# A three-stage attention layer kernel: one block instead of three, with named waits at the borders and early first loads

## The chip, the cores and the metric

The kernel runs on one core of a Trainium2 chip. The time is the device time of one execution in microseconds (us), and the median of three runs is taken. A core has five instruction streams: TensorE (PE) for matrix products and transposes, VectorE (DVE), ScalarE (ACT), GpSimd (POOL), and SyncE (SP), which here issues every DMA transfer. The streams meet only through semaphores: an instruction can raise one when it is done, and another stream can wait until it has reached a count.

## The reference

One transformer layer over x of 4 x 2048 tokens of 256 numbers, all in float32, with 16 heads of 16 numbers and blocks of 64 tokens:

```
q, k, v = x @ Wq + bq, x @ Wk + bk, x @ Wv + bv           # per head: 32 blocks of 64 tokens
block 0 of the queries sees all 2048 keys; block i sees the keys of blocks i-1, i, i+1
a = softmax(q k^T / 4) v ;  x1 = layernorm(x + a @ Wo + bo)
fp4(z): blocks of 16 along the last axis, scaled by max|z|/6 and rounded to {0, .5, 1, 1.5, 2, 3, 4, 6}
h = silu(fp4(x1) @ fp4(w_gate)^T) * (fp4(x1) @ fp4(w_up)^T)          # 704 wide
out = layernorm(x1 + fp4(h) @ fp4(w_down)^T)
```

## The kernel before

The work is in three functions, called one after the other, and each opens a block of its own (`nc.Block()`, lines 268, 547 and 1083). A block hands each engine its stream. Where one block ends and the next begins, every engine passes a barrier that waits for all five.

**project** takes 16 tiles of 512 tokens. PE transposes the tile (line 397), multiplies it with the weights of q and k (line 410) and of v (line 418). ACT and DVE take the results out of PSUM and split the numbers of q and k into a high and a low part. SP writes them to the DRAM buffers `parts` (line 331) and `v_scr` (line 343). At step 12 SP already loads the queries, keys and values of the first head group, and POOL prepares two of three head buffers and copies (spreads) the queries of group 0 into the layout `qs`. SP ends the stage with waits for all stores, since group loads of the next stage read what they wrote.

**attend** takes 32 head groups (two heads of one batch entry each), with three head buffers in rotation. For a group PE first makes 20 units of scores in `max_ps` (lines 686, 690), of which DVE takes row maxima (lines 924, 932); PE turns the maxima (line 772), DVE splits them into `m_hi` and `m_lo`, and SP copies them into the queries (line 612), so that the second round of scores (`exp_ps`, line 701) comes out with the maximum subtracted. ACT exponentiates, PE multiplies with the values (line 718) and turns the result (line 765), DVE divides (line 953), and SP stores it in the DRAM buffer `attn_scr` (line 616). The maxima of a group are made while the group before it is exponentiated; 8 of the 20 units are made even one group earlier. At the start POOL clears the third head buffer (`zero_buffer`, line 165) and spreads the queries of group 1 (line 205), then ACT copies the marks of buffer 0 into it (lines 878, 879), and only then may SP load group 2 (`load_q(2, 2)`). In the last group SP loads the quantised weights, PE turns them (line 781), and ACT and DVE leave them split in the buffer `wide`.

**finish** takes 64 tiles of 128 tokens in a software pipeline of 12 depths: in one step each engine works on several tiles of different age. SP loads the attention output of tile n (`a_in`, line 1117) and x (`x_in`, line 1121), each into two buffers; a load waits until the buffer is free. PE transposes `a_in` (line 1151) and the quantised x1 (line 1155), multiplies with Wo and with the weights of the feed-forward part (lines 1137 to 1139); POOL adds the bias to `x_in` (line 1269), takes square roots of the variance and does part of the rounding; the sum with `x_in` is DVE's (line 1359). SP copies the normed x1 aside (`x1_kept`, line 1124) and stores the output (line 1127). SP's stream is in program order, so a wait in it holds every transfer behind it.

What sets the order is the code as written, with `run_steps` laying out the steps of a pipeline: the first `fill` steps and the last `lag` steps unrolled, and a hardware loop between them.

## Time and profile before

| | us |
|---|---|
| median of the 3 runs | 1378.79 (1377.94 to 1381.85) |
| the profiled execution | 1370.48 |
| its span, first to last instruction | 1368.4 |
| PE busy | 1282.7 (94%) |
| DVE busy | 1022.2 (75%) |
| ACT busy | 758.5 (55%) |
| POOL busy | 653.6 (48%) |
| mean granted clock of PE | 0.966 |

The profile shows one execution. Its page gives the busy time of each engine, and 40 slices of the span with the busy share of each engine in tenths. PE's row is nines nearly throughout and shows three soft spots: the first slices, the slices around 200 us and those around 820 us. The last two are the borders between the stages. A granted clock of 1.00 is TensorE at 2.4 GHz, 0.50 is 1.2 GHz. Times in the views count from the start of the span; "SPq" is the issue of a transfer by SP, and its landing is when its semaphore is complete.

### The profile page before, as it was taken

The page shows a single profiled execution, that of the slowest core. Times are in us where ns is not written, and L with a number is a line of the kernel's source. Part 1 is how long each engine was busy: PE and PEld are TensorE (multiplying, and loading weights), DVE is VectorE, ACT ScalarE, POOL GpSimd, SP SyncE. Part 2 cuts the span into 40 slices and gives each one's busy share as a digit, 9 for nine tenths or more (in the row PEclk, how much of TensorE's full clock was granted, in tenths as well). Part 3 has the DMA queues.
Part 4 walks back from the last instruction along what each step waited for, and adds up shares of the span by engine and source line. Part 5 has one row for each costly group of instructions (what it writes and reads, how often), then busy time and mean ns, then how long its engine had stood idle before and what let it go on. Part 6 is the DMA issues. An engine that isn't in the chain of part 4 may idle for free. (4 is left out here: it accounts for less than half of the span.)

```text
span 1368.4 us, 34733 instructions
## 1 busy us (share of the span) xinstructions
PE 1282.7 (94%) x11332; PEld 1070.0 (78%) x11332; DVE 1022.2 (75%) x2073; ACT 758.5 (55%) x1138; POOL 653.6 (48%) x729
## 2 busy tenths in 40 slices
PE   6989769999999999999999976899999999999997
PEld 5877657777777777777777754798898889899886
DVE  4975346666666666666766624999999999999996
ACT  3333214565655556565655653666666666666663
POOL 9257112222221122222211005898888888888874
PEclk9999886999999999999999996999999999999999
DMA  7999998788888888888888224222222223222200
GB/s 244 314 315 317 261 274 105 112 121 119 120 118 114 124 123 112 118 121 117 119 119 114 49 89 93 48 74 69 62 70 70 62 67 73 63 62 71 65 32 28
DMA packets 182529, 162.38 MB, mean 119 GB/s; under 512 B 86608, under 2 KB 154832, under 8 KB 176336
## 3 DMA queue, kind: packets, MB, share of 16 engines
q1 hardware_dynamic: 182480, 161.75, 58.7%
q8 instruction: 28, 0.46, 0.1%
q14 instruction: 21, 0.17, 0.0%
HBM read 90.18 MB, written 61.54 MB: 111 GB/s over the span
## 5 line engine op out<-in xcount | busy, mean ns | idle before, releaser
L868 ACT ACTIVATE at_prob<-at_exp_ps 128x1024 f32<-128x1024 f32 x320 | 310.5, 1022 | 191.4 <-PE at_exp_ps L701 191.4
L924 DVE TENSOR_REDUCE at_mx<-at_max_ps 128x2 f32<-128x384 f32 x480 | 248.8, 550 | 115.0 <-PE at_max_ps L686 113.0
L205 POOL CAST at_qs<-at_q_in 64x2048 fp32r<-64x2048 f32 x64 | 121.1, 1892 | 444.8 <-PE at_exp_ps L701 404.1
L701 PE MATMUL at_exp_ps<-at_qs,at_ks 128*128 128x128 f32 (+2 forms) x1056 | 208.0, 336 | 1.9 <-DMA at_qs<-at_m_lo 1.9
L686 PEld LDWEIGHTS at_max_ps<-at_ks,at_qs 128*128 128x128 f32 x992 | 153.4, 197 | 60.2 <-issue 22.9
L718 PE MATMUL at_o_ps<-at_prob,at_vals 128*17 128x64 f32 (+3 forms) x4608 | 199.8, 286 | 0.0
L686 PE MATMUL at_max_ps<-at_ks,at_qs 128*128 128x192 f32 (+1 forms) x992 | 188.5, 297 | 11.6 <-PEq L243 9.2
L701 PEld LDWEIGHTS at_exp_ps<-at_qs,at_ks 128*128 128x128 f32 x1056 | 154.3, 196 | 14.7 <-DMA at_qs<-at_m_lo 2.2
L718 PEld LDWEIGHTS at_o_ps<-at_prob,at_vals 128*17 128x17 f32 x4608 | 123.4, 98 | 47.4 <-issue 20.0
L1137 PE MATMUL fi_gu_ps<-wide,fi_ax_hi 128*128 128x512 f32 (+1 forms) x384 | 144.9, 377 | 1.8 <-DVE fi_h L1323 1.8
L1241 ACT ACTIVATE fi_hs<-fi_hn 128x704 f32<-128x704 f32 x64 | 50.8, 794 | 171.1 <-DVE fi_hn L1345 171.1
L1138 PE MATMUL fi_gu_ps<-wide,fi_ax_lo 128*128 128x512 f32 (+1 forms) x384 | 144.6, 377 | 0.0
L1139 PE MATMUL fi_gu_ps<-wide,fi_ax_hi 128*128 128x512 f32 (+1 forms) x384 | 144.4, 376 | 0.0
L1272 POOL TENSOR_TENSOR fi_hd<-fi_hc,fi_hd 128x704 f32<-128x704 bf16 x64 | 99.2, 1550 | 50.6 <-DVE fi_hd L1319 50.6
L932 DVE TENSOR_REDUCE at_mx<-at_max_ps 128x1 f32<-128x512 f32 x128 | 88.1, 689 | 42.0 <-PE at_max_ps L690 39.1
L1137 PE MATMUL fi_wd_ps<-wide,fi_hT_hi 128*128 128x256 f32 x384 | 108.8, 283 | 1.6 <-DVE fi_res L1361 0.9
L1138 PE MATMUL fi_wd_ps<-wide,fi_hT_lo 128*128 128x256 f32 x384 | 108.0, 281 | 0.0
L1139 PE MATMUL fi_wd_ps<-wide,fi_hT_hi 128*128 128x256 f32 x384 | 107.9, 281 | 0.0
L1275 POOL TENSOR_TENSOR fi_hq<-fi_hd,fi_h_max 128x704 f32<-128x704 f32 x64 | 89.1, 1392 | 9.1
L1137 PEld LDWEIGHTS fi_gu_ps<-wide,fi_ax_hi 128*128 128x128 f32 x384 | 72.3, 188 | 14.0 <-issue 2.0
L1138 PEld LDWEIGHTS fi_gu_ps<-wide,fi_ax_lo 128*128 128x128 f32 x384 | 72.2, 188 | 11.9
L1139 PEld LDWEIGHTS fi_gu_ps<-wide,fi_ax_hi 128*128 128x128 f32 x384 | 72.2, 188 | 11.8
(137 smaller groups left out, 2790.0 us busy)
## 6 DMA issues: line engine op xcount, KB each, us to landing
parts<-wide SPq DMA_DIRECT2D x64, 512.0 KB, 5.4
at_q_in<-parts SPq DMA_DIRECT2D x192, 128.0 KB, 8.0
at_ks<-parts SPq DMA_DIRECT2D x192, 128.0 KB, 4.8
v_scr<-pr_v_out SPq DMA_DIRECT2D x32, 272.0 KB, 6.6
at_vals<-v_scr SPq DMA_DIRECT2D x64, 136.0 KB, 7.9
fi_x_kept<-fi_x SPq DMA_DIRECT2D x64, 136.0 KB, 2.1
pr_x_in<-in_L_attn_x_dram SPq DMA_DIRECT2D x16, 512.0 KB, 7.1
attn_scr<-at_attn SPq DMA_DIRECT2D x64, 128.0 KB, 6.3
```

What stands on the lines that cost most here:

```text
L205: pool.tensor_copy(heads.qs[buf][rows, :, j], heads.q_in[buf][rows].rearrange("p (b i) -> p b i", i=BLK)).then_inc(heads.q_spread, 1)
L686: last = pe.matmul(out[:, i * WIN:i * WIN + n], q[:, qb].rearrange("p j i -> p (j i)"), k[:, qb * BLK:qb * BLK + n], start=True, stop=True)
L701: return pe.matmul(exp_ps[u % 2][:, at:at + n * P], k[:, t * P:(t + 1) * P], q[:, first:first + n].rearrange("p b j i -> p (b j i)"), star ...
L718: return pe.matmul(o_ps[quad:quad + VC, dst * BLK:(dst + src.stop - src.start) * BLK], vals[buf][:, t, j], blocks[:, u, src, j], start=fir ...
L868: act.activation(prob[:, u], exp_ps[u % 2][:], ACT.Exp, scale=SCALE).then_inc(exp_done, 1)
L924: dve.tensor_reduce(mx[buf][:, 2 * w + 1:2 * w + 3], max_ps[v % 2][:, 0:2 * WIN].rearrange("p (i k) -> p i k", i=2), AX.X, ALU.max).then_i ...
L932: dve.tensor_reduce(mx[buf][:, at:at + 1], max_ps[v % 2][:], AX.X, ALU.max).then_inc(max_taken, 1)
L1137: pe.matmul(dst, lh, rh, start=first, stop=False)
L1138: pe.matmul(dst, ll, rh, start=False, stop=False)
L1139: return pe.matmul(dst, lh, rl, start=False, stop=last_)
L1272: pool.tensor_tensor(hd[:, t.odd], hc[:, t.odd], hd[:, t.odd], ALU.subtract).then_inc(hg_done, 1)
L1275: pool.tensor_tensor(blocks(hq[:, t.odd, 0:FF]), blocks(hd[:, t.odd]), each_of_block(h_max[:, t.odd]), ALU.mult).then_inc(hq_done, 1)
```

## The change

The three stages share one block, and the barriers at the two borders are gone. In their place each engine waits, at the start of its part of a stage, for what it needs of the stage before: `project` returns `all_stored`, `psum_read` and `sbuf_free`, and `attend` returns `buffers_read`, `weights_made` and `normalised`. The buffers that are used on both sides of a border (`mx`, `m_hi`, `m_lo`, `attn`, `rsum`, and `a_in`, `x_in`, `bob` of the last stage) are laid out so that they overlap nothing of the other stage. SP loads `bob`, two tiles of `x_in` and four tiles of `a_in` in the last head group; `a_in` has four buffers instead of two. In the last stage SP's stream runs two steps further ahead of its two stores. The memsets at the start of `finish` wait for one another.

```diff
@@ run_steps @@
+    bounds = (fill // unroll, steps // unroll) if by_turn else (fill // 2, steps // 2, unroll // 2)
+    with eng.Fori(*bounds) as i:
+        pair = i * (unroll // 2) if by_turn else i
@@ new @@
+A_BUFS, X_BUFS = 4, 2
+def load_attention(sp, ahead, attn_scr, t, n):
+    a_t = attn_scr.rearrange("b g p t r -> b t p g r")
+    sp.dma_start(ahead.a_in[:, t.quarter].rearrange("p (g r) -> p g r", g=HG), a_t[n // PAIRS, n % PAIRS]
+                 ).then_inc(ahead.a_loaded[t.quarter], 16)
+def load_input(sp, ahead, x, t):
+    sp.dma_start(ahead.x_in[:, t.odd], x.rearrange("b (t p) d -> (b t) p d", p=P)[t.n]
+                 ).then_inc(ahead.x_loaded[t.odd], 16)
@@ project, SP @@
             run_steps(sp, TILES, 2, step, peel=LOAD_AT + 1)
-            sp.wait_ge(w_stored, 16 * 3)
-            for i in range(2):
-                sp.wait_ge(stored[i], 16 * STORES * TILES // 2)
@@ project, end @@
+        def all_stored(eng):
+            eng.wait_ge(w_stored, 16 * 3)
+            for i in range(2):
+                eng.wait_ge(stored[i], 16 * STORES * TILES // 2)
+        def psum_read(eng):
+            eng.wait_ge(lo_done, QK * TILES)
+            eng.wait_ge(v_added, SUB * TILES)
+        def sbuf_free(eng):
+            eng.wait_ge(v_done, TILES)
+            psum_read(eng)
+            all_stored(eng)
@@ attend, SP @@
+            def load_ahead():
+                sp.dma_start(ahead.bob[:], bo.rearrange("(o d) -> o d", o=1).broadcast_to([P, D])).then_inc(ahead.bias_in, 16)
+                for n in range(X_BUFS):
+                    load_input(sp, ahead, x, Tile(0, n))
+                for c in range(CH):
+                    sp.wait_ge(attn_out[c], 16 * HG)
+                for n in range(A_BUFS):
+                    load_attention(sp, ahead, attn_scr, Tile(0, n), n)
             load_v(1, 1)
+            projected.all_stored(sp)
             maxima(0, 0)
             load_q(2, 2)
@@
                     load_weights()
+                    load_ahead()
@@ attend, POOL @@
+            projected.sbuf_free(pool)
+            pool.wait_ge(q_spread, GH)
             zero_buffer(pool, heads, BUFS - 1)
@@ attend, PE @@
             for v in range(MAXES):
                 max_unit(0, 0, 0, v)
+            projected.psum_read(pe)
             turn_maxima(0, 0)
@@ attend, ACT @@
+            projected.sbuf_free(act)
             act.wait_ge(preset[BUFS - 1], ZEROED)
@@ attend, DVE @@
+            projected.psum_read(dve)
             dve.memset(o_ps[:], 0.0).then_inc(o_zeroed, 1)
...
             for v in range(EARLY):
                 take_max(1, 1, v)
+            projected.sbuf_free(dve)
@@ attend, end @@
+        def buffers_read(eng):
+            eng.wait_ge(oT_done, GROUPS * CH)
+            eng.wait_ge(exp_done, GROUPS * UNITS)
@@ finish, SP @@
-            sp.dma_start(bob[:], bo.rearrange("(o d) -> o d", o=1).broadcast_to([P, D])).then_inc(bias_in, 16)
             def step(at):
-                if t := at(0):
-                    wait(sp, axT_done, t.n - 1)
-                    sp.dma_start(a_in[:, t.odd].rearrange("p (g r) -> p g r", g=HG),
-                                 a_t[t.n // PAIRS, t.n % PAIRS]).then_inc(a_loaded[t.odd], 16)
-                if t := at(1):
+                if (t := at(0)) and not (isinstance(t.n, int) and t.n < A_BUFS):
+                    sp.wait_ge(axT_done, t.n - A_BUFS + 1)
+                    load_attention(sp, ahead, attn_scr, t, t.n)
+                if (t := at(3)) and not (isinstance(t.n, int) and t.n < X_BUFS):
                     wait_from(sp, ln1, t, 2, LN, 1)
-                    sp.dma_start(x_in[:, t.odd], x_t[t.n]).then_inc(x_loaded[t.odd], 16)
-                if t := at(3):
+                    load_input(sp, ahead, x, t)
+                if t := at(5):
                     sp.wait_ge(x1_done, t.n + 1)
                     sp.dma_start(x1_kept[:, t.n], x1[:, t.odd]).then_inc(kept[t.odd], 16)
-                if t := at(LAG + 1):
+                if t := at(LAG + 3):
                     sp.wait_ge(y_done, t.n + 1)
                     sp.dma_start(out_t[t.n], y_out[:, t.odd]).then_inc(stored[t.odd], 16)
-            run_steps(sp, TILES, LAG + 1, step)
+            run_steps(sp, TILES, LAG + 3, step, 4, by_turn=True)
@@ finish, PE; ACT has buffers_read, DVE has buffers_read and normalised @@
+            attended.buffers_read(pe)
+            attended.weights_made(pe)
             pe.wait_ge(preset, PRESETS)
@@ finish, POOL @@
-            pool.memset(x1[:, :, :, QB:], LEAST).then_inc(preset, 1)
...
+            attended.buffers_read(pool)
+            for n, (dst, value) in enumerate(((x1[:, :, :, QB:], LEAST), (h[:, :, :, QB:], LEAST),
+                                              (hq[:, :, FF:], 0.0), (half[:], -0.5), (eps[:], EPS))):
+                wait(pool, preset, n)
+                pool.memset(dst, value).then_inc(preset, 1)
```

How the change moves instructions shows best on SP and POOL. SP at the border of project and attend, before (the branch is the end of project's block, `barrier_..._release` its barrier; `at_q_in<-parts` are the queries of group 1, `at_m_hi` the maxima of group 0):

```order
L343 DMA v_scr<-pr_v_out 64x8x136
L243 UNCONDITIONAL_BRANCH [waits pr_stored1,pr_stored0,pr_w_stored]
L584 UNCONDITIONAL_BRANCH [waits barrier_Pool_Activation_PE_DVE_SP_release]
L214 DMA at_q_in<-parts 16x2048 [waits at_preset1]
L214 DMA at_q_in<-parts 16x2048 x5
L223 DMA at_ks<-parts 16x2048 x6
L612 DMA at_qs<-at_m_hi 1x32x64 [waits at_m_split]
```

and now:

```order
L399 DMA v_scr<-pr_v_out 64x8x136
L652 UNCONDITIONAL_BRANCH
L271 DMA at_q_in<-parts 16x2048 [waits at_preset1]
L271 DMA at_q_in<-parts 16x2048 x5
L280 DMA at_ks<-parts 16x2048 x6
L690 DMA at_qs<-at_m_hi 1x32x64 [waits pr_stored1,at_m_split,pr_stored0,pr_w_stored]
```

The wait for the stores stands now behind the loads of group 1. On POOL, at the same border, it stands before the clearing of the third head buffer:

```order
L222 MEMSET at_q_in 128x2048 [waits pr_stored0,pr_w_stored,pr_stored1,pr_v_added,at_q_spread,pr_lo_done,pr_v_done]
L222 MEMSET at_vals 128x578 [waits at_preset2]
L222 MEMSET at_ks 128x2176 [waits at_preset2]
L222 MEMSET at_qs 128x4096 [waits at_preset2]
L262 CAST at_qs<-at_q_in 64x32x64 [waits at_q_spread,at_q_loaded1,at_preset2]
```

SP in the last head group and at the border of attend and finish, before:

```order
L604 DMA at_q_in<-in_L_attn_Wo_dram 128x2x256
L616 DMA attn_scr<-at_attn 256x1x128 [waits at_normed] x4
L517 UNCONDITIONAL_BRANCH [waits at_attn_out1,at_attn_out0]
L1110 UNCONDITIONAL_BRANCH [waits barrier_Pool_Activation_PE_DVE_SP_release]
L1112 DMA fi_bob<-in_L_attn_bo_dram 128x256
L1117 DMA fi_a_in<-attn_scr 128x8x32 x2
L1121 DMA fi_x_in<-in_L_attn_x_dram 128x256
L1117 DMA fi_a_in<-attn_scr 128x8x32 [waits fi_axT_done]
```

and now:

```order
L672 DMA at_q_in<-in_L_attn_Wo_dram 128x2x256
L676 DMA at_bob<-in_L_attn_bo_dram 128x256
L196 DMA at_x_in<-in_L_attn_x_dram 128x256 x2
L190 DMA at_a_in<-attn_scr 128x8x32 [waits at_attn_out1,at_attn_out0]
L190 DMA at_a_in<-attn_scr 128x8x32 x3
L694 DMA attn_scr<-at_attn 256x1x128 [waits at_normed] x4
L1205 UNCONDITIONAL_BRANCH [waits at_attn_out1,at_attn_out0]
L190 DMA at_a_in<-attn_scr 128x8x32 [waits fi_axT_done] x2
L196 DMA at_x_in<-in_L_attn_x_dram 128x256 [waits fi_ln1]
L1217 DMA fi_x_kept<-fi_x 128x272 [waits fi_x1_done]
```

Seven loads have moved ahead of the last four stores of the attention output; SP still waits for these stores before the next loads.

## Rows read from the trace of the kernel before

**Rows 1.** Waits, 187 to 240 us: engine, tile, line, releaser: us, times, longest

```profile
PE at_max_ps L686 <- PEq L243: 9.2, 1, 9.2
```

**Rows 2.** Waits, 815 to 850 us

```profile
PE fi_ax_ps L1151 <- DMA fi_a_in<-attn_scr: 11.2, 3, 7.8
```

**Rows 3.** Stage windows: us, busy us (instructions) by engine, clock, DMA share, GB/s

```profile
221.00:231.00 10.00, 9.78 (x57) 0.50 1.04 120
246.00:249.00 3.00, 3.00 (x32) 0.50 1.13 131
819.00:822.00 3.00, 0.00 (x0) 1.00 0.15 44
846.00:852.00 6.00, 6.00 (x23) 0.67 0.51 115
880.00:1330.00 450.00, 448.75 (x2937) 404.19 (x2936) 441.07 (x901) 294.10 (x567) 380.15 (x509) 1.00 0.25 65
```

**Rows 4.** Waits of all engines, 880 to 1330 us

```profile
PE fi_ax_ps L1155 <- POOL fi_xq L1299: 1.2, 4, 0.4
```

**Rows 5.** Timeline, first border: start, length, engine, instruction [idle before, releaser]

```profile
192.51 1.40 SPq L343 DMA_DIRECT2D v_scr<-pr_v_out  x1
199.00 1.81 POOL L165 MEMSET at_q_in<- 128x2048 f32 x1 [50.93 <-POOLq L243]
207.56 3.84 POOL L205 CAST at_qs<-at_q_in 64x2048 fp32r<-64x2048 f32 x2 [0.56 <-POOL at_qs L165]
212.55 1.89 ACT L879 CAST at_ks<-at_ks 6x2048 fp32r<-6x2048 f32 x1
214.73 1.14 PE L686 MATMUL at_max_ps<-at_ks,at_qs 128*128 128x192 f32 x4
218.44 2.89 SPq L214 DMA_DIRECT2D at_q_in<-parts  x6
243.95 2.04 PE L701 MATMUL at_exp_ps<-at_qs,at_ks 128*128 128x128 f32 x16 [1.88 <-DMA at_qs<-at_m_lo]
```

**Rows 6.** Transfers by line: KB each, median us to landing (from 193, from 203.9 us)

```profile
v_scr<-pr_v_out SPq DMA_DIRECT2D x1, 272.0 KB, 6.0
at_ks<-parts SPq DMA_DIRECT2D x2, 128.0 KB, 9.5
```

**Rows 7.** DMA traffic in a short window, as Rows 3

```profile
197.00:198.00 1.00, 0.50 0.03 8
```

**Rows 8.** Timeline, second border

```profile
788.89 0.71 SPq L604 DMA_DIRECT2D at_q_in<-in_L_attn_Wo_dram  x1
799.92 20.27 SPq L616 DMA_DIRECT2D attn_scr<-at_attn  x4
818.23 0.66 PE L765 MATMUL at_t_ps<-ident,at_oT 128*128 128x128 f32 x4 [0.71 <-ACT at_oT L873]
822.20 0.15 POOL L1258 MEMSET fi_x<- 128x32 f32 x1 [66.34 <-POOLq L517]
822.25 0.26 POOL L1259 MEMSET fi_h<- 128x88 f32 x1
826.67 0.66 PE L1151 MATMUL fi_ax_ps<-ident,fi_a_in 128*128 128x128 f32 x2 [7.79 <-DMA fi_a_in<-attn_scr]
837.60 0.73 POOL L1269 TENSOR_TENSOR fi_x_in<-fi_x_in,fi_bob 128x256 f32<-128x256 f32 x1 [2.49 <-DMA fi_x_in<-in_L_attn_x_dram]
```

**Rows 9.** The chain that ended last, in order of time: start, length, what

```profile
822.61 3.93 DMA fi_a_in<-attn_scr
829.00 0.21 PE fi_wd_ps L1137
834.54 2.99 DMA fi_x_in<-in_L_attn_x_dram
```

**Rows 10.** Timeline of SP in a step of the last stage

```profile
1002.24 0.33 SPq L1121 DMA_DIRECT2D fi_x_in<-in_L_attn_x_dram  x1
1007.95 0.51 SPq L1124 DMA_DIRECT2D fi_x_kept<-fi_x  x1
```

More of the change, by code:

```diff
@@ L92, in __init__ @@
         self.odd = c % 2
+        self.quarter = c % 4
+        self.turn = pair // 2 + c // 4
 def wait(eng, sem, count):
@@ L149 @@
     q_spread: object
+    mx: list
+    m_parts: list
+@dataclass
+class Attended:
+    buffers_read: object
+    weights_made: object
+    normalised: object
+@dataclass
+class Ahead:
+    a_in: object
+    x_in: object
+    bob: object
+    a_loaded: list
+    x_loaded: list
+    bias_in: object
+    attn: object
+    rsum: object
+    preset: object
+A_BUFS, X_BUFS = 4, 2
+ATTN_CHUNKS = 2
+def load_attention(sp, ahead, attn_scr, t, n):
[5 more added lines that the diff above has]
+                 ).then_inc(ahead.x_loaded[t.odd], 16)
+@dataclass
+class Projected:
+    all_stored: object
+    psum_read: object
+    sbuf_free: object
 def head_buffer(ctx, nc, i):
@@ L1148, in step @@
                 if t := at(0):
-                    pe.wait_ge(a_loaded[t.odd], t.half * 16 + 16)
+                    pe.wait_ge(a_loaded[t.quarter], t.turn * 16 + 16)
                     for c in range(DC):
-                        last = pe.transpose(ax_ps[:, c], a_in[:, t.odd, c * P:(c + 1) * P], ident[:])
+                        last = pe.transpose(ax_ps[:, c], a_in[:, t.quarter, c * P:(c + 1) * P], ident[:])
                 if t := at(XK):
@@ L1304, in _ @@
         def _(dve):
+            attended.buffers_read(dve)
+            attended.normalised(dve)
             def low(dst, turned, hi, hi_done, n, done):
```

75 lines of the change are left out of this document (39 added, 36 removed).

## The prediction

> **What bounds the kernel now.** I read the busy times of the page first, then the waits around the two borders and in the stretches between, then the clock by stretch, and last the timelines of the borders. PE is busy 94% of the span, so what moves the time is a hole in PE that is followed by dense work. In the last stage, from 880 to 1330 us, PE is busy 448.75 of 450 us at full clock [rows 3] and waits for other engines 1.2 us in all [rows 4]. In the head groups its one wait that matters is the 1.88 us before 243.95 [rows 5]. In such stretches every us by which the start moves forward moves the end, and nothing else there gives anything. The holes are at the borders: 9.2 us at the first, where PE waits for the barrier [rows 1], and 11.2 us in three pieces at the second, the longest 7.8 us, where it waits for `a_in` [rows 2]. The change touches both, and the question is for each what is late next.
>
> **First border: what goes.** The last store of v is issued at 192.51 and lands 6.0 us later, at 198.5 [rows 5, 6]. POOL goes on at 199.00 [rows 5], so the barrier itself costs 0.5 us, and the rest of the hole is the wait for the stores. Now PE begins the maxima of group 0 right behind its last product, and DVE takes them once its last sum of v is done, which is by 192.5, since that store waits for it: 6 us earlier. That is not the gain, because group 1 is not ready.
>
> **First border: what is late next.** Group 1 needs its queries spread by POOL, and POOL first clears the third head buffer, which overlaps buffers that project still stores from. So the clearing starts when the stores have landed, at 198.6 instead of 199.00, 0.4 us earlier. The spreading behind it ended at 211.40 (207.56 + 3.84) [rows 5] and ends now at 211.0. The keys of group 1 must be there too: the last ones were issued at about 204 and landed 9.5 us later, at 213.5 [rows 6]. The queue was idle from 197.1 (in the window from 197 its share is 0.03 [rows 7]) until the first loads issued at 199.0 took hold near 200. Now SP issues these loads from 194 on and they follow the stores directly, so they land some 2.8 us earlier, at 210.7. The two coincide. PE started the maxima of group 1 at 214.73 [rows 5] and starts them now at 211.05: 3.7 us earlier.
>
> SP's `load_q(2, 2)` stood behind the maxima of group 0 and was issued at 218.44. These are early now, but the load also waits for ACT's copies of the marks, which end at 214.44 (212.55 + 1.89) [rows 5] and follow POOL's clearing, so 214.0 now: 4.4 us earlier. The transfers of groups 2 and 3 follow it, and behind these stands `m_lo` of group 1, the one PE waited for until 243.95. PE arrives there 3.7 us earlier, the transfers 3.7 to 4.4 us earlier. I take 4.0 us for the first border; from there on PE is dense.
>
> The clock: PE ran at 0.50 from 221 to 231 us and again from 246 to 249 [rows 3]. From 199.00 to 214.73 group 0 took 15.7 us at most, so by 192.5 + 15.7 = 208.2 PE is through with it and then stands until 211. I expect the same low stretch behind this hole and count nothing. At the full level the 10 us would be 5 us shorter and the 3 us another 1.5: the upper bound is 4.0 + 6.5 = 10.5 us. The lower bound is that the stores land later because the loads of group 1 are in the queue too. From 194 to 197.1 there are 3.1 us of store traffic left; shared half and half with the loads it would end 3 us later, and clearing, spreading and copies with it: 4.0 - 3.0 = 1.0 us. No row before shows such a mixture, so I stay at 4.0, which is near the rows of this very place.
>
> A rule of the Trainium skill speaks against the early loads. "DMA: Bandwidth & Descriptors", section "Latency and other measured facts", gives HBM access 0.2 us on average and 2 us at high load, and calls the receipt the largest part of a transfer's fixed cost. Here the last store's packets end at 197.1 and it lands at 198.5 with nothing behind it in the queue, 1.4 us [rows 6, 7]. By that rule the receipt could come up to 1.8 us later with loads behind it, and the border would give 2.2 us instead of 4.0; no row shows the store under that load.
>
> **Second border.** PE's last transposes of attend end at 818.89 (818.23 + 0.66). POOL restarts at 822.20, SP issues `a_in` at 822.61, it takes 3.93 us to 826.54 [rows 9], and PE starts at 826.67 [rows 8]. All of that leaves PE's path, since four tiles of `a_in` are there. What is late next is POOL: it waits for `oT_done`, raised at 818.9, and runs five small memsets, now one after the other, before PE may start. The first two take 0.15 and 0.26 us [rows 8]; at 0.2 us each it is 1.0 us for all. A hand-over through a semaphore is 0.13 us (826.54 to 826.67); four of them are 0.5. So the presets are there at 818.95 + 1.0 + 0.5 = 820.45, and PE starts at 820.55: 6.1 us earlier. PE's other new waits are for things done by then. Bounds: 5.1 us, if a POOL that has stood for 66 us needs 1 us more to get going, and 7.7 us, if nothing but one hand-over lay between 818.89 and PE's start.
>
> Then the pipeline fills. PE does not bound that: the chain leads over x1 of tile 0 to SP, which copies it aside and only then loads `x_in` of tile 3 at 834.54, 2.99 us [rows 9], and POOL adds the bias at 837.60 [rows 8], 10.9 us after PE's start. In SP's new order the copy of tile 0, a load of `a_in` and `x_in` of tile 3 stand in the same sequence, since `x_in` keeps two buffers. So the four `a_in` buffers take away PE's other two waits (11.2 - 7.8 = 3.4 us), but POOL is late there, and I count nothing for them. What may shrink is PE's part of the chain: the clock was still 1.00 from 819 to 822 [rows 3], and PE stands now only 1.7 us, so the six products of the first output projection may cost half of their 0.21 us each [rows 9], 0.6 us; I take 0.5. The upper end is the stretch from 846 to 852 at 0.67 [rows 3], 2 us shorter at 1.00: 2.5 us for the filling, 0 at the lower end.
>
> **What is added.** SP's seven loads in the last group are issued from 789.60 on (788.89 + 0.71). At 0.71 us each that is 5.0 us, until 794.6; the next transfer, a store, waits for DVE until 799.92 [rows 8]. The cover left is 5.3 us; were it gone, a store would be late that nothing on PE waits for now. In the last stage SP runs two steps further ahead of its stores, yet each load stands behind the copy of x1 of the same age, counted in PE's steps. SP's loop has some more register instructions, but in one step SP is free 5.4 us, from 1002.57 (1002.24 + 0.33) to 1007.95 [rows 10]. PE's loop has the same instructions. Nothing for both.
>
> **The sum.** 4.0 + 6.1 + 0.5 = 10.6 us. The profiled execution took 1370.48 us and would take 1359.9. The median of the runs is 8.3 us above it; since the saving is two holes at fixed places, I take it off the median as it is: 1378.8 - 10.6 = 1368.2 us.
>
> **The rivals.** (B) The first border gives little, because stores and loads share the queue, or the keys of group 1 come later than 210.7. For it speaks that keys took 9.5 us to land there [rows 6], against it that the queue was idle for nearly 3 us [rows 7]. Price 3 us: 1371.2. (C) The clock comes back earlier at one of the borders. For it speaks that PE stands 1.7 us instead of 7.8 at the second border and has work from 190 on at the first; against it the hole before 211 and the many short waits while the pipeline fills. It gives 3 to 7 us more: 1361.2 to 1365.2, middle 1363.2. (D) The second border gives nothing that lasts, since SP still waits for the last stores (until about 822) before its next loads, and POOL's chain behind `x_in` comes at the old time. Against it: the load that matters was issued at 834.54 [rows 9], long after that. Then the first border alone stays: 1374.8. (E) Slower: the last stage's step grows. Place: SP's loop with its turn arithmetic, its new order, and PE's wait for one of four `a_in` buffers. PE is dense there, and the loop has 48 steps. To eat 10.6 us a step must grow by 0.22 us; at 0.35 us the kernel comes to 1378.8 - 10.6 + 16.8 = 1385.0. PE's waits of 1.2 us in 450 [rows 4] and SP's 5.4 free us [rows 10] speak against it.
>
> Another rule would cut the gain at both borders: "Runtime: NRT & Kernel Launch", section "Instruction fetch mechanics", says that a taken branch out of the fetched pages forces a fetch. A branch into the next stage's code still stands at each border. By the rows barrier and branch together cost 0.5 us at the first [rows 5, 6]; kept at both, they would leave 9.6 us of the sum.
>
> **How the numbers follow.** A change under 0.3%, 4.1 us, can't be told from none here. The forecast (8 to 13.5 us less, 1365.3 to 1370.8) has a chance of 0.60, B 0.15, C 0.13, D 0.07, E 0.03, and 0.02 is left for what I don't see. Faster: the forecast, B, C and half of D, 0.92; within 0.3%: the other half of D and the rest, 0.05; slower: E, 0.03. The range takes in the forecast, B, and most of C: 1361.5 to 1373.5.
>
> **What would show it.** At the first border: PE's maxima of group 0 from about 192, POOL's clearing at 198.6, PE's first maxima of group 1 at 211, the query load of group 2 at 214.0. Were the clearing after 200, B is right. At the second border: PE's first transposes of `a_in` 1.7 us after its last ones of attend, the bias of tile 3 some 10.4 to 10.9 us behind them, and then PE as dense as before in the last stage, with the same step. The prediction is wrong if PE's dense stretches start at the old times, or if the step has grown.

## The result and the profile after

| | before | after | ratio, 95% |
|---|---|---|---|
| first comparison, median of 5 and 5 runs | 1378.79 (1377.94 to 1381.85) | 1368.63 (1366.0 to 1371.35) | 0.9919 (0.9898 to 0.994) |
| again, median of 11 and 6 runs | 1378.23 (1375.52 to 1382.11) | 1367.58 (1365.27 to 1370.44) | 0.9925 (0.9909 to 0.9941) |

The kernel is 10.2 and 10.7 us faster; 10.6 us were forecast. The profiled execution took 1368.63 us. Its page says that PE is busy 3.7 us longer (1282.7 us before) for the same number of products; its mean granted clock is 0.964, before 0.966:

```profile
span 1366.5 us, 34694 instructions
PE 1286.4 (94%) x11332; PEld 1072.2 (78%) x11332; DVE 1021.9 (75%) x2073; ACT 758.9 (56%) x1138; POOL 657.2 (48%) x729
PEclk9999895999999999999999996999999999999999
```

The soft spots are still there. The waits of PE at the borders have new owners. From 187 to 240 us the 9.2 us behind the barrier [rows 1] are now:

```profile
POOL at_q_in L222 <- DMA v_scr<-pr_v_out: 54.9, 1, 54.9
PE at_max_ps L768 <- POOL at_qs L262: 6.5, 1, 6.5
```

A wait of 2.2 us for DVE's maxima of group 0 comes on top, so PE stands still for 8.7 us here, hardly less than before.

From 815 to 850 us, where `a_in` had held PE for 11.2 us [rows 2]:

```profile
PE fi_ax_ps L1250 <- POOL fi_xq L1395: 5.0, 2, 3.4
PE fi_ax_ps L1246 <- POOL fi_eps L1358: 1.4, 1, 1.4
```

The first of these two waits, for POOL's rounding of x1, was there before too, with 3.2 us.

The timeline of the first border in the kernel after (start, length, engine, instruction, idle before), answering to [rows 5]:

```profile
196.19 2.27 SPq L399 DMA_DIRECT2D v_scr<-pr_v_out  x2
198.51 4.57 SPq L271 DMA_DIRECT2D at_q_in<-parts  x6
205.54 1.81 POOL L222 MEMSET at_q_in<- 128x2048 f32 x1 [54.85 <-DMA v_scr<-pr_v_out]
213.60 3.83 POOL L262 CAST at_qs<-at_q_in 64x2048 fp32r<-64x2048 f32 x2
217.49 1.17 PE L768 MATMUL at_max_ps<-at_ks,at_qs 128*128 128x192 f32 x4 [6.48 <-POOL at_qs L262]
221.09 2.63 SPq L271 DMA_DIRECT2D at_q_in<-parts  x6
246.14 2.66 PE L783 MATMUL at_exp_ps<-at_qs,at_ks 128*128 128x128 f32 x16 [1.87 <-DMA at_qs<-at_m_lo]
```

And of the second, answering to [rows 8]:

```profile
822.25 0.66 PE L847 MATMUL at_t_ps<-ident,at_oT 128*128 128x128 f32 x4 [0.71 <-ACT at_oT L956]
822.97 0.16 POOL L1358 MEMSET fi_x<- 128x32 f32 x1 [62.57 <-PE at_t_ps L847]
823.92 0.10 POOL L1358 MEMSET fi_eps<- 128x1 f32 x1
824.27 0.66 PE L1246 MATMUL fi_ax_ps<-ident,at_a_in 128*128 128x128 f32 x2 [1.36 <-POOL fi_eps L1358]
```

**The stages must be compared piece by piece.** Project has the same work in all kernels here, yet its last sum of v ended anywhere between 191.5 and 197.2 us in the 14 profiles, and in the first one of the kernel before it ended earliest. Its end goes with the time that PE spent at half clock until then: 13.7 us of it in the profiles that end at 191.5 and 193.8 us, 17.1 us in six that end from 193.3 to 195.5, and 20.5 us in six that end from 195.8 to 197.2. Which of the two brings the other about is not shown. Absolute times of two profiles therefore hide the change: 818.89 and 822.91 for the end of attend look like a loss. So I cut each profile at four instructions. The table has, in us: the end of the last sum of v; from there to the exponents of group 1, the ones that wait for `m_lo`; from these to the end of attend's last transposes on PE; from there to the first transposes of `a_in`; from these to the end of the span; and the sum of the four pieces.

| profile | v ends | to group 1's exponents | rest of attend | border 2 | finish | sum |
|---|---|---|---|---|---|---|
| before | 191.54 | 52.41 | 574.94 | 7.78 | 541.73 | 1176.86 |
| before, second | 195.83 | 52.26 | 575.21 | 7.68 | 542.02 | 1177.17 |
| before, third | 195.48 | 53.65 | 576.72 | 7.67 | 541.98 | 1180.02 |
| after | 196.17 | 49.97 | 576.77 | 1.36 | 542.23 | 1170.33 |
| after, second | 193.25 | 49.41 | 577.14 | 1.35 | 542.35 | 1170.25 |
| first border alone | 193.75 | 49.51 | 577.00 | 7.30 | 542.54 | 1176.35 |
| second border alone | 193.85 | 52.32 | 575.19 | 1.36 | 541.48 | 1170.35 |
| one block, late loads | 194.74 | 49.67 | 576.79 | 7.07 | 544.93 | 1178.46 |
| early clearing | 195.77 | 45.62 | 574.58 | 1.36 | 542.27 | 1163.83 |
| stores first | 197.19 | 48.34 | 575.42 | 1.36 | 541.79 | 1166.91 |
| four `x_in` | 194.58 | 48.15 | 575.66 | 1.36 | 540.45 | 1165.62 |
| two `a_in` | 195.45 | 48.95 | 576.89 | 1.36 | 541.95 | 1169.15 |
| early clearing, four `x_in` | 197.16 | 45.27 | 574.92 | 1.36 | 540.99 | 1162.54 |
| early clearing, stores first | 196.74 | 48.65 | 574.43 | 1.35 | 542.23 | 1166.66 |

Before is 1178.0 as a mean of three, after 1170.3 of two: 7.7 us of the 10.2 to 10.7 lie in these pieces. The second border gives 6.35, and the first border, with all that it does to the rest of attend, 1.7 (the two pieces are 628.4 before and 626.65 after). The 1.7 leans on the third profile of the kernel before (630.4): against the first two (627.35 and 627.5) it is 0.7 to 0.8 us. A row of the table is one execution, and a profiled execution can be the fastest or the slowest of its kernel's runs.

### The profile page after: what moved, and what is told of

Its sections match the earlier page's. It is cut to its first block, busy times and chain, and to the rows that moved or that the text cites. A ratio compares the mean times of both kernels' runs of the same rounds, so it can differ in the third digit from the quotient of the medians.

```text
span 1366.5 us, 34694 instructions
## 1 busy us (share of the span) xinstructions
PE 1286.4 (94%) x11332; PEld 1072.2 (78%) x11332; DVE 1021.9 (75%) x2073; ACT 758.9 (56%) x1138; POOL 657.2 (48%) x729
## 4 chain that ended last, share of the span: by engine, by line
PE 76%; DMA 6%; POOL 6%; DVE 4%; issue 3%; SPq 2%; ACT 2%; POOLq 0%; DVEq 0%; ACTq 0%
PE at_o_ps L800 14%; PE at_exp_ps L783 13%; PE at_max_ps L768 10%; PE pr_qk_ps L463 4%; PE fi_gu_ps L1230 4%; PE fi_gu_ps L1232 4%; PE fi_gu_ps L1231 4%; DMA pr_x_in<-in_L_attn_x_dram 3%; PE fi_wd_ps L1230 3%; PE fi_wd_ps L1232 3%; PE fi_wd_ps L1231 3%; PE at_max_ps L772 3%; PE fi_hT_ps L1257 2%; PE at_t_ps L847 2%; PE pr_v_ps L471 2%
## 5 line engine op out<-in xcount | busy, mean ns | idle before, releaser
L768 PE MATMUL at_max_ps<-at_ks,at_qs 128*128 128x192 f32 (+1 forms) x992 | 188.1, 295 | 10.9 <-POOL at_qs L262 6.5
L1230 PEld LDWEIGHTS fi_gu_ps<-wide,fi_ax_hi 128*128 128x128 f32 x384 | 72.6, 189 | 13.7 <-issue 2.0
```

The lines of the kernel that those rows point to most:

```text
L768: last = pe.matmul(out[:, i * WIN:i * WIN + n], q[:, qb].rearrange("p j i -> p (j i)"), k[:, qb * BLK:qb * BLK + n], start=True, stop=True)
L1230: pe.matmul(dst, lh, rh, start=first, stop=False)
```

## The experiments

### The kernel before, again

> The kernel before, once more, for a second profiled execution. In the first pair of profiles project ended 4.6 us later in the changed kernel than before (last sum of v 191.5 against 196.2 us), though nothing in project was changed, and the saving of the two profiled executions is 1.9 us where the medians differ by 10.2. Theory 1 (the length of project varies from run to run by several us): this profile shows a project end other than 191.5 by 2 us or more, and a total near the median of 1378.8. Theory 2 (the change lengthened project, say by the place of buffers): the last sum of v ends within 1 us of 191.5 again. Time: ratio 1.00 within 0.3%.

1376.83 us (12 runs), 0.9991 (0.9979 to 1.0004) of the kernel before in the same comparison, whose median was 1378.28 (18 runs, 1374.6 to 1381.12). So a difference of 1.4 us is none, and single runs of one kernel lie 7 us apart. Its profile is the second line of the table: the pieces repeat within 0.3 us, project's end doesn't, as theory 1 had it.

### Each border alone

First border alone: project and attend in one block, `finish` in a block of its own, which issues its first loads itself.

```diff
-            block = frame.enter_context(nc.Block())
-            projected = project(...)
-            attended = attend(...)
+            with nc.Block() as first:
+                projected = project(...)
+                attended = attend(...)
...
+            block = frame.enter_context(nc.Block())
+            finish(nc, x, bo, attn_scr, out, heads, weights, attended, ahead, frame, block)
@@ attend, SP @@
-                    load_ahead()
@@ finish, SP: bob, a_in 0 and 1, x_in 0 and 1, a_in 2 and 3 are loaded here @@
```

> The change at the first border alone: project and attend share a block, finish has its own behind a barrier and makes its first loads itself (four a_in, two x_in buffers kept). My sum: 4.0 us less than before, 1374.8. Rival (the stores of v share the queue with the loads of group 1, as the first profile of the changed kernel suggests, landing 8.4 instead of 6.0 us after the issue): 1 to 2.5 us less, 1376.3 to 1377.8. If all of the change's 10.2 us sat here, 1368.6.

1371.88 us (7 runs), 0.9959 (0.9945 to 0.9973): 6.4 us less than before. That is more than my 4.0 and more than the rival's 1 to 2.5. The trace says less (below).

Second border alone: project in its own block, with its waits for all stores at the end, as before.

```diff
@@ project, SP @@
+            sp.wait_ge(w_stored, 16 * 3)
+            for i in range(2):
+                sp.wait_ge(stored[i], 16 * STORES * TILES // 2)
@@
+            with nc.Block() as first:
+                projected = project(...)
```

> The change at the second border alone: project ends with its waits for the stores and a barrier, attend and finish share a block and the early loads stay. My sum: 6.6 us less than before, 1372.2. The profiles of before and after put 6.4 us on it. Rival that the second border carries all: 1368.6.

1367.11 us (6 runs), 0.9925 (0.9908 to 0.9941): as fast as the whole change, as the rival had it and 5 us faster than my sum. The pieces of the traces say the same, 1170.35 against 1170.3. The first border is worth 6.4 us by the runs when it is changed alone, and nothing when it comes on top of the second. In the traces it is worth 1.7 alone (1176.35 against 1178.0) and nothing on top. The runs' 6.4 and 11.2 don't add up to 10.4, and I can't say why. So the whole change is shown to be worth no more than its second border, within the runs' interval of 2 to 3 us.

### One block, the first loads of the last stage late

```diff
@@ attend, SP @@
-                    load_ahead()
@@ finish, SP @@
+            sp.dma_start(bob[:], ...)
+            for n in range(2):
+                load_attention(sp, ahead, attn_scr, Tile(0, n), n)
+            for n in range(X_BUFS):
+                load_input(sp, ahead, x, Tile(0, n))
+            for n in range(2, A_BUFS):
+                load_attention(sp, ahead, attn_scr, Tile(0, n), n)
```

> The changed kernel with one block, but the first loads of a_in, x_in and the bias issued by finish, behind the last stores, not in the last head group. The barrier costs 0.4 to 0.5 us there, the transfer of a_in 3.9 us and the wait for the last stores 2.9 us. PE would wait for the load again: its first transposes 7 us behind the last ones of attend instead of 1.4. If the early loads carry the gain: 5 to 6 us slower than the changed kernel, 1374 to 1375. Rival (the barrier carries it, loads are hidden anyway): within 1 us of the changed kernel, 1368.6.

1371.19 us (6 runs, 1365.32 to 1375.17), 0.9944 (0.9923 to 0.9964): 2.6 to 3.6 us slower than the changed kernel, between the 5 to 6 that I expected and the rival's 1. The barrier at the second border is gone here, the loads are where they were, and PE waits as before. The same instruction in the first-border kernel, which has the barrier, and here:

```profile
827.56 0.66 PE L1242 MATMUL fi_ax_ps<-ident,at_a_in 128*128 128x128 f32 x2 [7.30 <-DMA at_a_in<-attn_scr]
```

```profile
828.27 0.66 PE L1242 MATMUL fi_ax_ps<-ident,at_a_in 128*128 128x128 f32 x2 [7.07 <-DMA at_a_in<-attn_scr]
```

Between these two kernels, which differ in the barrier alone, the wait differs by 0.2 us; the kernel before, whose last stage also issues its loads in another order, has 7.7 to 7.8. It is the early loads that take 6 us off this wait (7.07 here, 1.36 in the changed kernel). The finish piece of this profile is 2.4 us longer than that of the first border alone (544.93 against 542.54), 1.8 of it by the transposes of tile 8; its execution was the slowest of the six runs, and the cause wasn't looked for.

### POOL's clearing freed of the stores

The memory of the third head buffer, which POOL clears and ACT copies into, must be free of project's last products (`v_done`) and the reads of its results; what the last stores of v read lies elsewhere. So only what POOL and ACT do after it has to wait for the stores:

```diff
@@ project, end @@
+        def weights_read(eng):
+            eng.wait_ge(v_done, TILES)
+            psum_read(eng)
@@ attend, POOL @@
-            projected.sbuf_free(pool)
+            projected.weights_read(pool)
             pool.wait_ge(q_spread, GH)
             zero_buffer(pool, heads, BUFS - 1)
...
             pool.wait_ge(q_spread, 2 * GH)
+            projected.all_stored(pool)
@@ attend, ACT @@
-            projected.sbuf_free(act)
+            projected.weights_read(act)
...
+            projected.all_stored(act)
```

> The changed kernel, but POOL clears the third head buffer, and ACT copies the marks into it, as soon as the products of v and the readers of the projection's PSUM are done; the wait for the stores stands behind these, ahead of what overlaps stored buffers (POOL's memsets of the weights' buffer, ACT's first exponentials). Theory (POOL's clearing behind the last store is what is late at the first border): the clearing starts 0.1 us after the last sum of v instead of 8.3 to 9.4 us, the maxima of group 1 start when the keys of group 1 are there, some 4 us earlier than in the changed kernel, and the kernel is 3 to 4 us faster than the changed one: 1365. Rival (the group 1 loads themselves, delayed by the shared queue, are just as late): within 1 us of the changed kernel, 1368.6.

1360.38 us (4 runs, 1358.73 to 1362.01), 0.9864 (0.9846 to 0.9882): 7 to 8 us faster than the changed kernel, twice what I expected, and in each of its runs faster than any run of that one. By the pieces it is 6.5 us (1163.83 against 1170.33). Its first border:

```profile
195.98 1.81 POOL L223 MEMSET at_q_in<- 128x2048 f32 x1 [46.32 <-DVE pr_v_out L551]
213.88 2.89 SPq L272 DMA_DIRECT2D at_q_in<-parts  x6
215.32 1.14 PE L774 MATMUL at_max_ps<-at_ks,at_qs 128*128 128x192 f32 x4 [4.71 <-DMA at_ks<-parts]
241.39 1.90 PE L789 MATMUL at_exp_ps<-at_qs,at_ks 128*128 128x128 f32 x16
```

POOL clears 0.21 us behind the last sum of v, instead of 9.4. PE gains less than that in its first maxima of group 1 (19.55 us behind the last sum of v instead of 21.3), since the keys are late now. But SP's load of group 2 comes 6.8 us earlier (18.1 behind instead of 24.9), and the wait for `m_lo` at the exponents of group 1 is gone. With it goes a stretch at half clock. The windows from 247 to 255 us of the kernel after and from 241 to 260 us here (clock third from the end):

```profile
247.00:255.00 8.00, 8.00 (x66) 5.63 (x65) 2.14 (x5) 2.64 (x3) 0.00 (x0) 0.57 1.01 118
```

```profile
241.00:260.00 19.00, 19.00 (x230) 14.88 (x231) 13.01 (x29) 11.31 (x14) 4.68 (x4) 1.00 0.89 129
```

PE was busy throughout both windows. In the kernel after, the 1.87 us of standing still before 246.14 were followed by 7 us at 1.2 GHz. The stretch at half clock at the border itself is shorter too, 30.7 us instead of 34.1 in both profiles after. The second 3 to 4 us, which my theory lacked, are in these two.

### Stores first, then the loads of group 1

```diff
@@ attend, SP @@
+            projected.all_stored(sp)
             load_q(1, 1)
             load_k(1, 1)
             load_v(1, 1)
-            projected.all_stored(sp)
             maxima(0, 0)
```

> The changed kernel, but SP waits for the last stores of project before it issues the loads of group 1, not behind them. Theory (the last store of v lands late, 8.4 instead of 6.0 us after its issue, since the loads share the queue): POOL's clearing comes 6.0 us behind the issue of the last store again, 2 us earlier than in the changed kernel; the keys then land later than the spreading ends, 15 us after the stores, and the first exp units of group 1 come 0 to 1 us later than in the changed kernel: 1369. Rival (something else than the loads makes the store late): the landing stays at 8 us and the kernel loses 4 us, 1372.6.

1363.65 us (5 runs), 0.9891 (0.9873 to 0.9908). No step back, but 4 to 5 us faster than the changed kernel: my theory had the stores right and the time wrong. Its first border:

```profile
204.26 2.66 SPq L271 DMA_DIRECT2D at_q_in<-parts  x6
204.34 1.81 POOL L222 MEMSET at_q_in<- 128x2048 f32 x1 [53.43 <-DMA v_scr<-pr_v_out]
219.04 1.14 PE L768 MATMUL at_max_ps<-at_ks,at_qs 128*128 128x192 f32 x4 [7.01 <-DMA at_ks<-parts]
219.90 3.26 SPq L271 DMA_DIRECT2D at_q_in<-parts  x6
245.53 1.90 PE L783 MATMUL at_exp_ps<-at_qs,at_ks 128*128 128x128 f32 x16
```

The stores land earlier when nothing follows them. The transfers from about 192 us on, of the kernel after and of this one (KB each, median us to landing):

```profile
v_scr<-pr_v_out SPq DMA_DIRECT2D x2, 272.0 KB, 7.3
```

```profile
v_scr<-pr_v_out SPq DMA_DIRECT2D x2, 272.0 KB, 5.7
```

So the clearing starts 7.15 us behind the last sum of v (9.4 after, 7.5 before). PE's first maxima of group 1 are even late, 21.85 us behind it, for want of keys. What counts is further on: the load of group 2 goes out at 22.7 us instead of 24.9, the copies of `m_lo`, which stand behind the transfers of groups 2 and 3, land in 2.7 us (median) instead of 5.6, PE doesn't wait for them, and the clock stays up.

### Four buffers for x, two for the attention output

Four `x_in` buffers, all loaded in the last head group (`x_in[:, t.quarter]`, `X_BUFS = 4`):

```diff
-A_BUFS, X_BUFS = 4, 2
+A_BUFS, X_BUFS = 4, 4
@@ finish, SP @@
-                if (t := at(3)) and not (isinstance(t.n, int) and t.n < X_BUFS):
-                    wait_from(sp, ln1, t, 2, LN, 1)
+                if (t := at(1)) and not (isinstance(t.n, int) and t.n < X_BUFS):
+                    wait_from(sp, ln1, t, X_BUFS, LN, 1)
```

> The changed kernel with four buffers for x_in too, all four loaded in the last head group, and a load of x_in waits only for the tile four before. My step on the filling of the last pipeline says that x_in of tile 3 is its bound, behind the copy of x1 of tile 0, and that four a_in buffers give nothing. Then the bias of tile 3 comes some 2.9 us earlier (POOL's idle time before it in the profile of the changed kernel is 2.85 us), and the kernel takes 2 to 3 us less: 1366. Rival (POOL or PE's products are next at once): less than 0.7 us, 1368.

1367.34 us (6 runs), 0.9917 (0.9901 to 0.9934). The bias of tile 3 comes 7.4 us behind the first transposes instead of 11.1, 3.8 us earlier where I expected 2.9. The finish piece is 540.45 us instead of 542.3, 1.8 us, but the medians differ by only 0.2 to 1.3 us from the changed kernel. In its own profile (1362.23 us) the attend pieces are short as well, which x can't cause.

Two `a_in` buffers, and SP's order of before:

```diff
-A_BUFS, X_BUFS = 4, 2
+A_BUFS, X_BUFS = 2, 2
@@ finish, SP @@
-                if (t := at(3)) and not (isinstance(t.n, int) and t.n < X_BUFS):
+                if (t := at(1)) and not (isinstance(t.n, int) and t.n < X_BUFS):
...
-                if t := at(5):
+                if t := at(3):
                     sp.wait_ge(x1_done, t.n + 1)
...
-            run_steps(sp, TILES, LAG + 3, step, 4, by_turn=True)
+            run_steps(sp, TILES, LAG + 1, step)
```

> The changed kernel with a_in in two buffers again, SP's stream of the last stage in the order of before, and two tiles of a_in and x_in loaded in the last head group. If four a_in buffers give nothing, as my working says: the same time as the changed kernel within 0.7 us, 1368.6, bias of tile 3 still 10.9 us behind the first transposes. Rival (the four buffers carry part of the gain): 2 to 3 us slower, 1371.

1367.01 us (6 runs), 0.9913 (0.9897 to 0.9929), its finish piece 541.95 us. The third and fourth buffer of `a_in` and the new order of SP give nothing and cost nothing.

### The changed kernel, again

> The changed kernel once more, for a second profile. Theory: its places repeat as distances: from the end of the last sum of v to the exponents of group 1 50.0 us (kernel before 52.4), the clearing 8 to 9.5 us behind the last sum of v, from there to the last transposes of attend 576.8 (before 574.9), first transposes of a_in 1.4 behind those (before 7.8). Time 1368.6, ratio 0.992 to the kernel before. Rival: attend's 1.8 us more belong to the one execution, then 575 here and the time nearer 1366.

1367.58 us (6 runs), as in the first table. The pieces repeat: the clearing 9.05 us behind the last sum of v, the exponents of group 1 49.4, the rest of attend 577.1, the border 1.35. Its wait for `m_lo` is shorter, 1.25 us, and so is the dip of the clock behind it, but a later dip is longer (below), so that the sum comes out the same. Attend's longer rest is not of one execution: the rival falls (it is 576.8 to 577.1 in the five profiles with this first border, though the third profile of the kernel before, with a longer dip of the clock, has 576.7 too).

### Early clearing with four x buffers

Both edits shown above.

> The changed kernel with two edits: POOL and ACT clear and copy without waiting for the stores of v (only for the reads of the buffers), and x_in has four buffers. Theory: the first edit is worth 8 us as in its own run, the second about 1 (1367.3 against 1368.6): 1359 to 1360, ratio 0.986. Rival: the profile of the four x_in buffers alone had its end 3 us earlier behind the bias of tile 3, so 1356 to 1357.

1359.04 us (4 runs, 1357.2 to 1361.69), 0.9855 (0.9837 to 0.9873): the fastest kernel here, 19.2 us faster than the kernel before. The rival, 1356 to 1357, falls. Of the gain the two further `x_in` buffers may have 1.3 us (finish 540.99 instead of 542.27); the medians alone don't tell this from nothing.

### Early clearing with stores first

Both edits shown above.

> The changed kernel with POOL's clearing freed of the stores of v, and with SP's wait for these stores ahead of its loads of group 1. Theory: with the clearing freed, nothing on PE's path waits for the stores any more, and the keys of group 1, issued behind the stores, come late instead: PE starts the maxima of group 1 1.5 to 3 us later behind the last sum of v than with the loads first (19.6 us there), and the time is 1361 to 1363 instead of 1360.4. Rival: what cost time was the mixing of loads and stores in the queue itself; then the order is worth something here too, and the time is 1356 to 1359.

1364.23 us (5 runs), 0.9899 (0.9883 to 0.9914), 3.9 us slower than the early clearing alone. The order that helped the changed kernel hurts once POOL doesn't wait for the stores, for then the keys of group 1 are the last thing to come:

```profile
196.95 1.81 POOL L223 MEMSET at_q_in<- 128x2048 f32 x1 [45.99 <-DVE pr_v_out L551]
219.48 1.14 PE L774 MATMUL at_max_ps<-at_ks,at_qs 128*128 128x192 f32 x4 [7.90 <-DMA at_ks<-parts]
```

That is 22.7 us behind the last sum of v against 19.55, as the theory had it; the time is a little above its 1361 to 1363. The rival, that the mixing of loads and stores costs time by itself, falls.

### The kernel before, a third time

> The kernel before once more, for a look at an execution with a mean clock like that of most of its runs (0.959 to 0.963; its two profiles so far had 0.966 and 0.964 and took 1370.5 and 1375.3 us, the median is 1378). Theory: its borders repeat (from the last sum of v to the last transposes of attend 627.4 us, 7.7 from there to the first transposes of a_in), and if the mean clock is 0.963 or less, there is a stretch at 0.50 somewhere that the first two profiles lack, about 8 us long for 0.003 of the mean clock and worth half of that, 4 us. Rival: the stretches are the same and the time lies in project, whose last sum of v ended between 191.5 and 197.2 in the profiles; then it ends after 197 here.

1379.13 us (8 runs); the profiled execution took 1377.45 at a mean clock of 0.962. Both theory and rival had something. Project ended 3.9 us later than in the first profile. And there was a longer stretch at half clock, right behind a longer wait for `m_lo`. The first exponents of group 1 here, and the windows of 20 us from 53 us behind the last sum of v on, of this execution and then of the first profile of the kernel before:

```profile
249.13 3.11 PE L701 MATMUL at_exp_ps<-at_qs,at_ks 128*128 128x128 f32 x16 [2.96 <-DMA at_qs<-at_m_lo]
...
248.48:268.48 20.00, 19.35 (x198) 14.92 (x199) 10.05 (x23) 8.68 (x10) 0.16 (x1) 0.83 0.59 84
```

```profile
244.54:264.54 20.00, 20.00 (x226) 15.32 (x226) 12.20 (x27) 10.78 (x12) 2.54 (x2) 0.91 0.71 103
```

At 0.83 some 6.8 of the 20 us are at half clock, at 0.91 3.6. The piece up to group 1's exponents is 1.2 us longer and the rest of attend 1.8, together 3 us. The first profile of the kernel before, on which the prediction was built, was its fastest execution (1370.48 us; all its other runs took 1372.9 us and more): project ended earlier than in any other profile, and the dip behind the wait was the short one, as in the second profile.

## Why the prediction was right, point by point

**First border: 4.0 us forecast, 3.1 measured to the exponents of group 1 (means of three and two profiles), 1.7 by the end of attend.** The barrier's hole turned into one behind POOL, as said. The failed term is the clearing: forecast 0.4 us earlier, it starts 9.4 and 9.05 us behind the last sum of v instead of 7.5, so 1.6 to 1.9 us later. The last two stores land in 7.3 to 7.5 us (their median) where they had 5.7 to 6.0; the very last one, which POOL waits for, in 8.2 and 7.9 us where it had 6.0 to 6.3 [rows 6]. This was rival B's mechanism, and the run with the stores first shows it: with no load behind them they land in 5.7 us. The other failed step is the premise that the third head buffer overlaps what project still stores from. By the declarations it begins where project's buffers begin and takes 35.6 KB of a partition, and `v_out`, which the last stores read, begins 44.0 KB behind that place. The clearing never had to wait for the stores, and the wait cost 7 to 8 us, as the early clearing shows. The queue, idle from 197 before [rows 7], was full in the kernel after:

```profile
197.00:205.00 8.00, 6.77 (x22) 4.71 (x22) 6.56 (x13) 0.00 (x0) 0.00 (x0) 0.66 1.07 233
```

The Trainium skill's "DMA: Bandwidth & Descriptors", section "Latency and other measured facts" (HBM access 0.2 us on average, 2 us at high load), had led to 2.2 us for this border. The measured amount is near it: 1.5 to 1.7 us more to land for the two stores, some 2 us for the last one, with the loads behind. Whether the receipt or the sharing of the queue takes it, no run here separates.

The next two steps carry the same 2 us: PE's maxima of group 1 come 21.3 and 21.0 us behind the last sum of v instead of 23.2 (forecast 3.7 us earlier, it was 1.9 to 2.2), and the load of group 2 at 24.9 and 24.6 instead of 26.9 (forecast 4.4, it was 2.0 to 2.3). The wait for `m_lo` stayed, 1.87 and 1.25 us, as the forecast had it.

**What the forecast left out: the rest of attend.** Up to the turned maxima of group 2, the five comparable profiles (after, after again, first border alone, late loads, two `a_in`) are 61.9 to 64.6 us behind the last sum of v, those with a barrier there (the three of the kernel before, second border alone) 65.3 to 68.3: 2.9 us at the medians (62.5 against 65.4). The forecast counted nothing for the clock at this border; its stretch at half clock is 34.1 us in both profiles after and 37.6 in the three before, 1.7 us of PE's work if it is dense, and so far in the direction of rival C. Then two things take back a part.

From group 2 to group 31 the kernels with a block shared by project and attend take 527.0 to 527.5 us (ten profiles), those with a block's border there 526.1 to 526.3 (four): 0.9 us. Every third group, one in each pass of the loop, takes 18.21 to 18.26 us instead of 18.15, and group 5, the first of these, 18.50. (With the second border alone, whose loop also shares a block, but with the last stage, that first one is 18.33.) The cause wasn't tried.

And the clock: in the last group PE waits 3.9 to 4.8 us for the weights (`wq_scr`), in all kernels, and then runs at half clock for a while. That while was 6.8 us in the first two profiles of the kernel before and in the first one after, and 10.2 us in the third one before and in the second one after, worth some 1.7 us. Over all 14 profiles it is 6.8 us in five and 10.2 in nine; which of the two comes is chance as far as I can see. The windows of 12 us from 8 us behind the turned maxima of group 31 on, first of the second profile after, then of the first one before:

```profile
790.74:802.74 12.00, 11.32 (x81) 9.27 (x82) 2.50 (x6) 4.59 (x8) 0.00 (x0) 0.57 0.76 219
```

```profile
791.26:803.26 12.00, 10.99 (x87) 9.43 (x88) 3.45 (x8) 6.04 (x11) 0.00 (x0) 0.72 0.37 147
```

**Second border: 6.1 us forecast, 6.35 measured** (7.78, 7.68 and 7.67 against 1.36 and 1.35). Its steps: the presets run one after the other from 822.97 to 824.02, 1.05 us, forecast 1.0; the hand-overs take 0.3 us, not 0.5. Beside these the 1.36 us have no room for the cost of a branch, so that rival fell here too. SP's seven early loads took longer: 8.8 us from 793.84 to 802.68, not 5.0: of the four loads of `a_in` the second and the third took 2.1 and 4.0 us to issue, where the same load takes 0.4 us at the median of the whole trace. What held SP there wasn't tried. Of the cover of 5.3 us that I named 0.5 was left, for the next store waits for DVE until 803.18:

```profile
793.84 0.50 SPq L676 DMA_DIRECT2D at_bob<-in_L_attn_bo_dram  x1
795.48 7.20 SPq L190 DMA_DIRECT2D at_a_in<-attn_scr  x4
803.21 21.02 SPq L694 DMA_DIRECT2D attn_scr<-at_attn  x4
```

So the store was not late, and the error cost nothing.

**Filling: 0.5 us forecast, 0 measured** (it is 0.4 us longer, with 542.23 and 542.35 against 541.73 to 542.02). The bias of tile 3 comes 11.1 and 10.7 us behind the first transposes in the two profiles after, 10.9 to 11.1 before. That `x_in` bounds it and `a_in` doesn't, held: two `a_in` buffers are as fast, four `x_in` take 1.3 to 1.8 us off. The last stage's step has not grown: PE is busy 448.5 and 448.1 of 450 us, before 448.75 [rows 3]; rival E falls. And the second border's gain lasts to the end of the span within 0.4 us; rival D falls. The clock did not come back earlier there: from the border on PE ran at half clock for 23.9 us in the first two profiles before and in the first one after, and for 20.5 in the second one after (27.3 in the third before).

```profile
880.00:1330.00 450.00, 448.48 (x2931) 405.67 (x2929) 439.16 (x899) 293.95 (x565) 383.12 (x510) 1.00 0.25 64
```

**The sum.** 10.6 us forecast, 10.2 and 10.7 measured; but by the traces' pieces 1.7 + 6.35 - 0.4 = 7.7. The mechanism of the second border was right, but that the total fits to within half a microsecond is luck: the prediction took 4.0 for the first border, 2.3 too many, and 0.9 too many for the filling, and something that it did not have made up for both. The 3 us that the runs show beyond the pieces were seen in no trace of this pair. In the profiles project's end is not among them: means 194.3 us before and 194.7 after. A part may be the clock: of the 67 runs of the kernel before whose mean clock is on record beside its profiles, the median is 0.962 (0.959 to 0.965), and its three profiles had 0.966, 0.964 and 0.962; the changed kernel's eleven runs had 0.964 to 0.967, median 0.965. A difference of 0.003 over 1375 us is 8 us at half instead of full clock, 4 us of PE's work if it is dense there. The runs of the kernel before say the same by themselves: its twelve at 0.959 took 1379.9 us on average, its seven at 0.964 1375.7. At the same mean clock the two kernels are closer than their medians, and as close as the pieces: 1375.7 against 1368.2 at 0.964 (seven and two runs), 1374.3 against 1368.1 at 0.965 (two and seven). The third profile of the kernel before shows one place where the clock is lost, and the stretch at the first border, 3.4 us shorter after, is another; why the runs of the kernel before lie lower is not shown. That the clock is the whole remainder is argued and not shown, and the runs' interval (plus or minus 2 to 3 us) would hold most of it. So the gap between the profiled 1370.48 and the median, which the prediction left alone because the saving is at fixed places, was itself partly a matter of these places.

## What to carry to other kernels

Where a barrier is replaced by waits, ask of each wait whether it covers what the instruction really touches: the clearing waited for stores from other memory, and naming the right condition gave 7 to 8 us, not much less than the whole change. Loads put close behind stores in one queue delay their landing; do this only where nobody waits for the stores. And cut profiles at named instructions before comparing them, for a stage ahead of the change that varies by 6 us hides a change of 8.

## What the runs showed that was not expected

- A short hole of PE in dense work was followed, 0.7 to 2.4 us after its end, by a stretch at 1.2 GHz in every profile that has one. Behind waits for `m_lo` of 1.88, 1.77, 2.96, 1.87 and 1.25 us (before three times, after twice) stood 3.4, 3.4, 6.8, 6.8 and 3.4 us at 0.50, and 3.4 behind the waits of 0.93 to 1.85 us in five other kernels; without the wait there was none, in four profiles. The dip costs half its length, mostly about as much as the hole, but equal holes (1.88 and 1.87) had dips of 3.4 and 6.8 us.
- The last two stores of v land in 5.7 to 6.2 us with nothing behind them in the queue (six profiles), and in 6.4 to 7.5 us with the loads of group 1 behind them (eight).
- A barrier of all five engines cost 0.2 us where it was taken away alone (7.30 to 7.07 us, one profile each), and 0.5 us lay between the last landing and POOL's restart at the first border. What made both borders long was what stood beside it.
- The head loop took 0.06 to 0.1 us more in each pass, and 0.35 in the first, when its block also held project's code, with the same instructions in the loop.
